# A recurrent block's last layer: GpSimd and ScalarE take over steps of VectorE, and every engine's order changes

## The diff under test

GpSimd adds the first layer's gated term to `X` (`add_x`) for sequences 2 to 7, multiplies the gate by `h` (`update_gated`) and multiplies the result by `G1` (`gate_out`). ScalarE makes `HS1` as `XN1` times a row scale (`d_scaled`) and does the affine steps of both sigmoids by `Copy` with scale and bias. VectorE keeps the statistics, `XN1`, the clips, the scans and the products that read PSUM. VectorE's statistics move ahead of `d_gated(b, 0)`, its scan behind `d_gated(b, 3)`; ScalarE's SiLU of the front moves ahead of the gates; TensorE transposes `HS1` first and does two convolution products behind `d_roots`. The diff, cut to its core (new semaphores' declarations and some first-sequence guards are left out):

```diff
@@ GpSimd @@
+            def add_x(b):
+                tiles = slice(b * TPS, (b + 1) * TPS)
+                pool.wait_ge(d_sg, b + 1)
+                pool.tensor_tensor(X[:, tiles, :], X[:, tiles, :], Y0[:, tiles, :], ALU.add).then_inc(d_xp, 1)
             def scales(b):
                 pool.wait_ge(d_mv, b + 1)
-                link(pool.tensor_scalar(R1, MV1[:, :, 1], LN_EPS, None, ALU.add))
-                link(pool.tensor_tensor(R1, R1, HALF[:, 0:TPS], ALU.pow))
+                if b >= 1:
+                    pool.wait_ge(d_xn, b)
+                    pool.wait_ge(d_hs, b)
+                link(pool.tensor_scalar(RH, MV1[:, :, 1], LN_EPS, None, ALU.add))
+                pool.tensor_tensor(R1, RH, HALF[:, 0:TPS], ALU.pow).then_inc(d_r1, 1)
+                pool.wait_ge(d_r1, b + 1)
                 link(pool.tensor_tensor(R2, R1, R1, ALU.mult))
                 link(pool.tensor_tensor(R2, R2, MV1[:, :, 1], ALU.mult))
                 link(pool.tensor_scalar(R2, R2, RMS_EPS, None, ALU.add))
-                link(pool.tensor_tensor(R2, R2, HALF[:, 0:TPS], ALU.pow))
-                pool.tensor_tensor(RH, R1, R2, ALU.mult).then_inc(d_r, 1)
+                pool.tensor_tensor(R2, R2, HALF[:, 0:TPS], ALU.pow).then_inc(d_r, 1)
+            def update_gated(b):
+                pool.wait_ge(d_gp, b + 1)
+                pool.wait_ge(d_ht, b + 1)
+                pool.tensor_tensor(GTE, GTE, HP1[:, PAD:], ALU.mult).then_inc(d_u1, 1)
             def update(b):
                 pool.wait_ge(d_w, b + 1)
+                pool.wait_ge(d_u1, b + 1)
                 pool.tensor_tensor(GTE, GTE, CLP, ALU.mult).then_inc(d_v, 1)
+            def gate_out(b):
+                pool.wait_ge(d_s, b + 1)
+                pool.wait_ge(d_fg, b + 1)
+                pool.tensor_tensor(OF, OF, G1, ALU.mult).then_inc(d_of, 1)
...
                 rms(b)
                 if b + 2 < NSEQ:
                     front(b + 2)
+                    add_x(b + 2)
                 if b + 1 < NSEQ:
+                    update_gated(b + 1)
                     update(b + 1)
                 if b + 2 < NSEQ:
                     scales(b + 2)
+                gate_out(b)
                 if b + 3 < NSEQ:
                     both(b + 3)
@@ TensorE @@
             def d_turn(b):
-                pe.wait_ge(d_xn, b + 1)
+                pe.wait_ge(d_hs, b + 1)
...
                 for i in range(TPS):
-                    pe.transpose(B[0][:, i * P:(i + 1) * P], XN1[:, i, :], ident)
+                    mm = pe.transpose(B[1][:, i * P:(i + 1) * P], HS1[:, i, :], ident)
+                mm.then_inc(d_trh, 1)
                 for i in range(TPS):
-                    mm = pe.transpose(B[1][:, i * P:(i + 1) * P], HS1[:, i, :], ident)
+                    mm = pe.transpose(B[0][:, i * P:(i + 1) * P], XN1[:, i, :], ident)
                 mm.then_inc(d_tr, 1)
...
                     d_gates(b + 1)
-                    d_conv(b + 1, LOCAL, CONV_PARTS[0])
                 d_roots(b)
                 if not last:
-                    d_conv(b + 1, *CONV_PARTS)
+                    d_conv(b + 1, LOCAL, CONV_PARTS[1])
@@ VectorE @@
+            def d_later_stats(b):
+                dve.wait_ge(d_xp, b - 1)
+                d_stats(b)
+                d_stats_settled(b)
             def d_front3(b):
                 dve.wait_ge(d_mv, b + 1)
-                dve.wait_ge(d_r, b + 1)
+                dve.wait_ge(d_r1, b + 1)
...
-                    dve.tensor_scalar(XN1[:, i, :], x, MV1[:, i, 0:1], R1[:, i:i + 1], ALU.subtract, ALU.mult)
-                    s = dve.tensor_scalar(HS1[:, i, :], x, MV1[:, i, 0:1], RH[:, i:i + 1], ALU.subtract, ALU.mult)
+                    s = dve.tensor_scalar(XN1[:, i, :], x, MV1[:, i, 0:1], R1[:, i:i + 1], ALU.subtract, ALU.mult)
                 s.then_inc(d_xn, 1)
             def d_decay(b):
-                dve.wait_ge(d_td, b + 1)
-                dve.tensor_scalar(DEC, DEC, 2 * DECAY_LO - 1, 2 * DECAY_HI - 1, ALU.max, ALU.min).then_inc(d_dec, 1)
-                dve.wait_ge(d_dec, 2 * b + 1)
-                dve.tensor_scalar(DEC, DEC, 0.5, 0.5, ALU.mult, ALU.add).then_inc(d_dec, 1)
+                dve.wait_ge(d_da, b + 1)
+                dve.tensor_scalar(DEC, DEC, DECAY_LO, DECAY_HI, ALU.max, ALU.min).then_inc(d_dec, 1)
-            def d_update(b):
-                dve.wait_ge(d_tg, b + 1)
-                dve.scalar_tensor_tensor(out=GTE, in0=GTE, scalar=1.0, in1=HP1[:, PAD:], op0=ALU.add, op1=ALU.mult)
+            def d_floor(b):
                 dve.wait_ge(d_cum, b + 1)
...
                 dve.tensor_tensor(OF, B[7][:], MIX, ALU.add).then_inc(d_s, 1)
-                dve.wait_ge(d_s, b + 1)
-                dve.wait_ge(d_fg, b + 1)
-                dve.tensor_tensor(OF, OF, G1, ALU.mult).then_inc(d_of, 1)
...
                 if not last:
                     d_local(b + 1, 1)
                     d_local(b + 1, 2)
-                    d_decay(b + 1)
                 d_h2_of(b)
                 if not last:
+                    d_decay(b + 1)
                     d_cumulate(b + 1)
+                if front:
+                    d_later_stats(b + 2)
                 d_gated(b, 0)
+                if front:
+                    d_aggregate(b + 2)
                 if not last:
-                    d_update(b + 1)
+                    d_floor(b + 1)
                 d_gated(b, 1)
-                if front:
-                    d_front2(b + 2)
                 if not last:
                     d_local(b + 1, 3)
-                    d_scan(b + 1)
                 d_gated(b, 2)
                 d_gated(b, 3)
+                if not last:
+                    d_scan(b + 1)
                 if front:
                     d_front3(b + 2)
                 d_sum(b)
@@ ScalarE @@
             def d_turned(b):
-                act.wait_ge(d_tr, b + 1)
+                act.wait_ge(d_trh, b + 1)
...
                 act.activation(GTE, B[bank + 1][:], ACT.Tanh, bias=HB[:, 1:2], scale=0.5).then_inc(d_tg, 1)
+                act.wait_ge(d_td, b + 1)
+                act.activation(DEC, DEC, ACT.Copy, bias=0.5, scale=0.5).then_inc(d_da, 1)
+                act.wait_ge(d_tg, b + 1)
+                act.activation(GTE, GTE, ACT.Copy, bias=1.0).then_inc(d_gp, 1)
+            def d_scaled(b):
+                act.wait_ge(d_xn, b + 1)
+                act.wait_ge(d_r, b + 1)
+                for i in range(TPS):
+                    s = act.activation(HS1[:, i, :], XN1[:, i, :], ACT.Copy, scale=R2[:, i:i + 1])
+                s.then_inc(d_hs, 1)
...
                 d_square(b)
                 if not last:
                     d_turned(b + 1)
-                if not last:
                     d_local0(b + 1)
-                    d_gates(b + 1)
                 d_gate1(b)
                 if not last:
                     d_xturned(b + 1)
-                d_silu(b, 0)
                 if front:
                     d_front2(b + 2)
+                if not last:
+                    d_gates(b + 1)
+                d_silu(b, 0)
                 d_silu(b, 1)
                 d_gate1_silu(b)
                 d_silu(b, 2)
                 d_silu(b, 3)
+                if front:
+                    d_scaled(b + 2)
```

More of the change, by code:

```diff
@@ L323, in build @@
         d_own = sem("d_own")
+        d_xp, d_r1, d_hs, d_trh, d_da, d_gp, d_u1 = (
+            sem(n) for n in ("d_xp", "d_r1", "d_hs", "d_trh", "d_da", "d_gp", "d_u1"))
         d_got = sem("d_got")
@@ L574, in _ @@
             scales(1)
+            update_gated(0)
             update(0)
@@ L1205, in d_early_gate, with d_add_x @@
                                          op0=ALU.add, op1=ALU.mult).then_inc(d_g0, 1)
-            def d_front2(b):
+            def d_add_x(b):
                 dve.wait_ge(d_sg, b + 1)
-                early = isinstance(b, int) and b < 2
-                dve.scalar_tensor_tensor(out=X[:, tiles(b), :], in0=Y0[:, tiles(b), :], scalar=0.5 if early else 1.0,
+                dve.scalar_tensor_tensor(out=X[:, tiles(b), :], in0=Y0[:, tiles(b), :], scalar=0.5,
                                          in1=X[:, tiles(b), :], op0=ALU.mult, op1=ALU.add).then_inc(d_x1, 1)
@@ L1213, in d_front2, with d_stats @@
                 dve.wait_ge(d_x1, b + 1)
+            def d_stats(b):
                 for i in range(TPS):
@@ L1216, in d_front2, with d_aggregate, d_stats_settled @@
                 s.then_inc(d_own, 1)
-                dve.wait_ge(d_zero, 3)
+            def d_aggregate(b):
+                for i in range(TPS):
+                    s = dve.bn_aggr(MV1[:, i, :], ST1[:, i, :])
+                s.then_inc(d_mv, 1)
+            def d_stats_settled(b):
                 if not (isinstance(b, int) and b == 0):
@@ L1220, in d_front2 @@
                 dve.wait_ge(d_own, b + 1)
-                for i in range(TPS):
-                    s = dve.bn_aggr(MV1[:, i, :], ST1[:, i, :])
-                s.then_inc(d_mv, 1)
+            def d_front2(b):
+                d_add_x(b)
```

(34 more changed lines are left out.)

## What the kernel has to compute

```python
xn = layernorm(x)
h = rmsnorm(xn, norm1_w)                       # the second normalised copy, HS1 in the kernel
local = causal_depthwise_conv(h, conv_w)       # 7 taps
decay = clip(sigmoid(h @ Wdecay + bdecay), 0.05, 0.95)
gate = sigmoid(h @ Wgate + bgate)
updates = gate * h
cumdecay = exp(cumsum(log(decay)))             # along the sequence
state = cumsum(updates / maximum(shifted(cumdecay), 1e-7)) * cumdecay * state_scale
mem = (h @ Wk) @ M.T @ Wmem * mem_scale
mixed = xn + concat(local, state, mem) @ Wc + bc
h2 = rmsnorm(mixed, norm2_w)
s = mixed + (silu(h2 @ Wg) * (h2 @ Wup)) @ Wdown
g = silu(tanh(xn @ weight @ aux_weight1 @ aux_weight2 + bias))
out = x + s * g
```

## Where the time went without the edit

| what | value |
|---|---|
| time, median of 3 runs | 628.24 us (624.75 to 629.97) |
| profiled execution | 624.81 us, its span 622.5 us |
| TensorE busy in the span | 549.4 us (88%) |
| VectorE busy | 405.1 us (65%) |
| ScalarE busy | 258.5 us (42%) |
| GpSimd busy | 246.2 us (40%) |
| mean granted TensorE clock | 0.944 of full speed |

### Its profile

How to read it: one execution, slowest core, us unless ns; L and a number is a source line. 1 busy time by engine, 2 the same in 40 slices (tenths; PEclk the granted TensorE clock), 3 DMA queues, 4 the chain that set the end, 5 groups by cost and what they waited for, 6 DMA issues and landing times.

```text
span 622.5 us, 13285 instructions
## 1 busy us (share of the span) xinstructions
PE 549.4 (88%) x3235; PEld 406.1 (65%) x3236; DVE 405.1 (65%) x1181; ACT 258.5 (42%) x743; POOL 246.2 (40%) x420
## 2 busy tenths in 40 slices
PE   7987899999949999999999998547988988979986
PEld 4845566676639999999999997433443443543542
DVE  6879887777705556555565555366778867777723
ACT  4333546455424554545555454422331422422411
POOL 6300356656623444444444444252424335244100
PEclk9669999999959999999999999858999999999989
DMA  9990452111117788888887881900000000000000
GB/s 293 218 190 19 152 188 93 55 58 44 39 35 220 240 235 235 239 229 242 230 238 230 232 239 48 263 0 0 0 18 0 17 17 0 17 17 0 17 17 17
DMA packets 54458, 72.29 MB, mean 116 GB/s; under 512 B 6288, under 2 KB 41136, under 8 KB 54176
## 3 DMA queue, kind: packets, MB, share of 16 engines
q1 hardware_dynamic: 39888, 58.35, 34.5%
q0 software_dynamic: 4320, 8.92, 4.3%
q10 hardware_dynamic: 10224, 4.73, 2.7%
HBM read 54.15 MB, written 15.74 MB: 112 GB/s over the span
## 4 chain that ended last, share of the span: by engine, by line
PE 46%; DVE 11%; issue 7%; POOL 4%; SPq 2%; DMA 1%; ACT 1%; DVEq 0%; ACTq 0%; POOLq 0%
PE bank L770 10%; PE bank L778 10%; PE bank L787 10%; SPq L424 2%; PE bank L896 2%; PE bank L853 2%; PE bank L902 2%; DVE W1E L1291 1%; DVE SPARE L1232 1%; PE bank L846 1%; DVE X L1210 1%; POOL SPARE L544 1%; PE bank L762 1%; PE bank L847 1%; PE bank L881 1%
## 5 line engine op out<-in xcount | busy, mean ns | idle before, releaser
L1170 DVE SCALAR_TENSOR_TENSOR AR<-bank,B1T,AR 128x128 f32<-128x128 f32 x284 | 80.1, 345 | 72.0 <-ACT AR L1498 61.4
L1498 ACT ACTIVATE AR<-bank,BGT 128x128 f32<-128x128 f32 x284 | 81.2, 368 | 59.0 <-PE bank L770 55.8
L515 POOL DMA_INDIRECT rows_y<-YO,DST x71 | 69.7, 982 | 79.6 <-DVE YO L1154 70.7
L471 POOL DMA_INDIRECT slots_x<-XR,SLOT x64 | 62.6, 979 | 88.5 <-DVE TEXP L1065 44.2
L770 PE MATMUL bank<-AR,WGE 128*128 128x128 f32 x568 | 76.6, 279 | 0.2 <-ACT AR L1491 0.2
L778 PE MATMUL bank<-AR,WGE 128*128 128x128 f32 x568 | 75.9, 277 | 0.0
L787 PE MATMUL bank<-W2E,AR 128*128 x568 | 75.3, 276 | 0.5 <-DVE AR L1170 0.5
L770 PEld LDWEIGHTS bank<-AR,WGE 128*128 128x128 f32 x568 | 70.5, 195 | 0.6 <-issue 0.6
L778 PEld LDWEIGHTS bank<-AR,WGE 128*128 128x128 f32 x568 | 70.0, 194 | 0.0
L787 PEld LDWEIGHTS bank<-W2E,AR 128*128 128x128 f32 x568 | 69.1, 192 | 1.0 <-issue 0.9
L1413 ACT ACTIVATE AR<-bank,AR 128x512 f32<-128x512 f32 (+1 forms) x64 | 33.9, 530 | 66.7 <-DVE AR L1099 66.7
(11 more groups left out here) (184 smaller groups left out, 979.5 us busy)
## 6 DMA issues: line engine op xcount, KB each, us to landing
WGE<-in_wgu SPq DMA_DIRECT2D x71, 512.0 KB, 4.6
XG<-slots_x ACTq DMA_DIRECT2D x71, 65.0 KB, 4.1
slots_x<-W1E SPq DMA_DIRECT2D x7, 585.0 KB, 13.5
X<-in_x SPq DMA_DIRECT2D x8, 256.0 KB, 5.1
AR<-XNT SPq DMA_DIRECT2D x8, 256.0 KB, 4.0
W2E<-in_w SPq DMA_DIRECT2D x1, 2048.0 KB, 9.2
XR<-rows_y SPq DMA_DIRECT2D x8, 256.0 KB, 4.6
XNT<-rows_y SPq DMA_DIRECT2D x8, 256.0 KB, 5.4
```

The lines of the kernel that those rows point to most:

```text
L471: pool.indirect_dma_start(out=slots_x, out_offset=bass.IndirectOffsetOnAxis(ap=SLOT[:, k, n:n + 1], axis=0), in_=XR[:, n, :], in_offset=No ...
L515: pool.indirect_dma_start(out=rows_y, out_offset=bass.IndirectOffsetOnAxis(ap=DST[q][:, 0:1], axis=0), in_=YO[q % 2][:], in_offset=None).t ...
L1170: s = dve.scalar_tensor_tensor(out=HT[u][:, c, :], in0=B[3 + u][:, c * P:(c + 1) * P], scalar=B1T[:, bass.ds(e, 1), c], in1=ZB[u][:, c, :] ...
L1498: act.activation(ZB[u][:, c, :], B[1 + u][:, c * P:(c + 1) * P], ACT.Gelu, bias=BGT[:, bass.ds(e, 1), c]).then_inc(c_gelu, 1)
```

## Forecast, written ahead of the run

TensorE, busy 20.86 of 24 us, was taken as close to the bound, losing time to VectorE's order. Six steps saving 16.8 us, less 1.2 and 0.6 us, gave net 15 us: 613 us, 8 chances in 10 for 606 to 622 us.

## On the chip

Faster: a run takes 3.0% less time than it did.

The changed kernel takes 610.89 us (median of 4 runs, 607.38 to 611.43); the kernel before took 629.11 us beside it (624.75 to 634.52). The ratio is 0.970, 95% interval 0.966 to 0.975: 18.2 us faster, by the interval (0.0249 to 0.0342 of 629.11 us) 15.7 to 21.5 us.

What follows compares the result with a forecast made beforehand.

Steps and rivals of the forecast that it cites:

- The gain of a step: Last layer's pipeline: a step falls from 24.41 us to 21.6 us, near the 21.2 us that TensorE needs.
- What brings it: VectorE loses some 5 us of work a step; earlier statistics should make the scales ready before the feed-forward ends.
- TensorE's two waits: TensorE loses 1.5 us a step waiting for gated products and 1.0 us for normalised copies ahead of its transposes.
- Six steps with a front at 2.8 us, 16.8 us: Six pipeline steps that have a front save 2.8 us each, 16.8 us in all.
- The start pays 1.2 us: At the start, ScalarE's copy behind the scales costs about 1.2 us.
- The end pays 0.6 us: At the end, the slower last product costs 0.6 us.
- forecast net of 15 us: Whole kernel: 16.8 us saved in six steps, less 1.2 us at the start and 0.6 us at the end.
- The two engines hold each other up: GpSimd's and VectorE's operations delay each other; given as the reason to take 21.6 us a step, not 21.2 us.
- The other side: GpSimd's longer list brings scales and HS1 after TensorE's last products; steps keep 24.4 us or gain one; 632 us.

## Afterwards

### Why the prediction was right in its sum, and where its steps missed

The main cause of the 18 us is the place of the sum to X and of the statistics in VectorE's list, together with ScalarE's SiLU that feeds them. They now come ahead of the first gated product, so GpSimd has the row scales ready earlier: with the order alone 18.88 us after VectorE's last sum instead of 21.40 us, which is the 2.52 us by which that kernel's step is shorter. With the new order alone and no work moved, the kernel took 608.5 us (ratio 0.970, 0.965 to 0.976), as the full change did (610.9 us, ratio 0.970, 0.966 to 0.975), and its regular step was 21.89 us against 24.41 us before and 21.34 us after. With the scan put back to its old place, that order kept a step of 21.88 us, and with the scan alone moved in the kernel before it was 24.19 us. TensorE's own order brought nothing: with it put back in the full change the step was 21.33 us (606.8 us, ratio 0.968). ScalarE's early SiLU and the later place of the decay's clip were not tried apart from VectorE's early statistics; that the scales arrive earlier is shown, the share of each of these edits is not.

Point by point:

- **The gain of a step.** Forecast: 24.4 to 21.6 us, near what TensorE needs. Measured: 21.34 us, TensorE busy 20.99 us of it. Right.
- **What brings it.** The prediction led with some 5 us of work leaving VectorE and added the early statistics as a second help. This step failed. VectorE's busy time fell from 18.70 to 14.80 us a step, but the moved work alone (with the separate signal for the first row scale) left a step of 22.49 us (616.2 us, ratio 0.985), the order alone one of 21.89 us; both remove largely the same idle time (2.52 + 1.92 us a step apart, 3.07 us together). On top of the order, moving work brings 0.55 us a step, and the whole times do not resolve it. With the order alone, GpSimd's sum `Y0 + Y1` runs beside VectorE's first normalising operation, which takes 1.21 us instead of 0.35 us; in the one step without that sum the order-only kernel takes 21.02 us. So the 0.55 us may come from that sum's later place as well as from relief of VectorE; this was not tried.
- **TensorE's two waits.** The prediction took 1.5 us a step ahead of the down products and 1.0 us ahead of the transposes. The second is a mean over a stretch with an irregular step: in a regular step they are 1.52 and 1.35 us. Nor are they two independent losses. With the scan alone moved, the first fell to 0.41 us and the second grew to 2.23 us. The chain that closed the step was sum, statistics, scales, normalised copies, transposes.
- **Six steps with a front at 2.8 us, 16.8 us.** In the traces the first step is 2.9 us shorter and the next five together 13.9 us: 16.8 us. That the mean is so exact is luck: three regular steps gained 3.07 us each, and the last of the six only 1.90 us, as it was already short before (23.24 us). The seventh step, which the forecast left alone, became 0.8 us longer: net 16.0 us.
- **The start pays 1.2 us.** Wrong in sign, it gained 1.8 us. From GpSimd's first scale operation to TensorE's first transposes it took 6.98 us before and 5.22 us after: XN1 is made while GpSimd still computes the second scale, and ScalarE's four copies take 1.28 us, while before all eight VectorE operations came behind both scales.
- **The end pays 0.6 us.** The last product takes 1.26 us on GpSimd and took 0.69 us on VectorE: right. From the last addition to the end of the span it is another 1.1 us longer (4.65 against 3.51 us); its cause was not sought.

The sum from the first scale operation to the end, with 0.1 us more in the last step, is 1.8 + 16.0 - 0.1 - 0.6 - 1.1 = 16.0 us (15.9 us from the times themselves, 214.8 against 198.9 us). The profiled execution of the changed kernel reached that operation 2.0 us later, in a part with the same work, hence the 13.9 us between the spans; in its first 100 us the granted clock was 0.83, against 0.88 before. The 18.2 us between the medians hold further spread of this kind. Against the forecast net of 15 us, the start was 3.0 us better, and the seventh step, the last step and the end together 2.0 us worse. So the net came out close because misses of both signs nearly cancel.

- **The two engines hold each other up.** Forecast without a price. In one step of the changed kernel:

```profile
524.77 1.27 POOL L547 TENSOR_TENSOR X<-X,XR 128x512 f32<-128x512 f32 x1
...
525.37 0.96 DVE L1278 TENSOR_SCALAR WGE<-WGE 128x512 f32<-128x512 f32 x1
526.01 1.27 POOL L566 TENSOR_TENSOR WGE<-WGE,W2E 128x512 f32<-128x512 f32 x1
...
526.37 2.00 DVE L1282 TENSOR_TENSOR_SCAN W2E<-WGE,SPARE 128x512 f32<-128x512 f32 x1
```

  In the kernel with the new order and no work moved, GpSimd is idle at this point and the same two VectorE operations look like this:

```profile
524.31 0.42 DVE L1246 TENSOR_SCALAR WGE<-WGE 128x512 f32<-128x512 f32 x1
...
525.22 1.23 DVE L1252 TENSOR_TENSOR_SCAN W2E<-WGE,SPARE 128x512 f32<-128x512 f32 x1
```

  The clip and the scan together grow by 0.54 + 0.77 = 1.31 us, as much as the sum and the gate product cost VectorE undisturbed in that kernel (0.67 + 0.66 us). So against the new order alone these two moves relieve VectorE by nothing in this stretch. The Trainium skill, "SBUF — State Buffer", section "SBUF: two separate sides", says that the port pair which VectorE and GpSimd share is a lock, contended when a VectorE operation has two SBUF inputs or runs in a 2-port mode: who starts first holds it for the whole instruction. The trace agrees: the scan ends 1.09 us after GpSimd's product does (527.28 to 528.37 us), near its undisturbed length of 1.23 us.

- **The other side** (632 us, the scales late behind GpSimd's longer list) did not come: GpSimd is busy 12.42 us of a step of 21.34 us, near the forecast 13 us, and its first scale is ready 3.5 us before VectorE normalises.

### What to carry to other kernels

Try the order of a queue before moving work off its engine: an early place for what feeds a slow small chain on another engine (here statistics, then row scales) won 2.5 of 3.1 us a step without moving any work. Waits of the bound engine are not independent gains: remove one and see whether the next one grows by as much. When two edits can each remove the same idle time, only a run of each alone says which is needed; and elementwise work moved from VectorE to GpSimd is to be charged with what it adds to the VectorE operations beside it.

### What the runs showed of the hardware

A tiny GpSimd operation can be drawn out beside VectorE as well. With the new order alone, the last scale operation on 128x4 elements, which takes 0.20 us elsewhere, took 0.96 us, to 535.92 us, and the VectorE scan that had begun before it ended at 535.93 us. In the kernel before, another of them, 0.23 us elsewhere, took 1.70 us: it began beside a local product of VectorE (544.66 to 545.38 us) and ended at 546.53 us, where the scan behind that product ended at 546.51 us. In the other direction, VectorE's gated product, which reads PSUM, was not stretched: with the moved work alone one ran from 531.73 us for 0.68 us, wholly inside GpSimd's sum (531.60 us, 1.33 us long). The Trainium skill, "Perfetto Trace Analysis", section "Optimizing Scalar/DVE Operations", warns that moving operations between VectorE and GpSimd might not help because of their common port; by the 1.31 us above the trace agrees for the sum and the gate product.
